# A tokenizer's three convolutions: whole columns in five taps, or even and odd rows with a shared part

**Trace summary.** One profiled execution on the slowest core, in us unless ns is written; L12 is line 12 of the kernel. 1 busy time (PEld: TensorE's weight loads), 2 busy tenths in 40 slices (PEclk: granted clock), 3 DMA queues, 4 the chain that ended last, 5 costly groups with the idle time before them and its releaser, 6 DMA issues. The chain is left out here.

```text
span 3507.3 us, 65230 instructions
## 1 busy us (share of the span) xinstructions
PE 3211.0 (92%) x24288; PEld 2063.1 (59%) x24309; DVE 2108.9 (60%) x4367; ACT 1842.9 (53%) x4234; POOL 964.4 (27%) x976
## 2 busy tenths in 40 slices
PE   6999998999999999998988988999589999988999
PEld 6999986544656555535756553334356666655444
DVE  4666654303545444435956854444599999984777
ACT  1333324556565656555663533334366666664666
POOL 0000000100000000101725712222477777760000
PEclk9999999999999999999999989999799999998999
DMA  2000000000000000000000003221000000002676
GB/s 73 13 15 15 15 1 18 11 1 7 3 4 3 4 3 4 3 4 7 2 9 1 1 23 72 57 55 30 17 17 5 4 5 4 5 1 39 71 70 64
DMA packets 77808, 66.65 MB, mean 19 GB/s; under 512 B 20662, under 2 KB 75032, under 8 KB 77080
## 3 DMA queue, kind: packets, MB, share of 16 engines
q1 hardware_dynamic: 77496, 62.49, 10.4%
HBM read 55.58 MB, written 2.51 MB: 17 GB/s over the span
## 5 line engine op out<-in xcount | busy, mean ns | idle before, releaser
L707 ACT ACTIVATE p_hidden<-p_hid_ps,net_bias 128x344 f32<-128x344 f32 x816 | 382.5, 549 | 227.1 <-PE p_hid_ps L654 168.7
L680 PE MATMUL p_y_ps<-p_hidden,net_down 128*64 128x344 f32 x1632 | 284.8, 467 | 1.7 <-DVE p_hidden L756 1.6
L654 PE MATMUL p_hid_ps<-xn,net_up 64*128 64x344 f32 x1248 | 242.1, 489 | 8.2 <-PEq L316 4.6
L2427 POOL TENSOR_TENSOR p_qt<-p_qt,p_q_sum 97x512 f32<-97x512 f32 (+1 forms) x44 | 46.4, 1055 | 727.6 <-DVE p_q_sum L2381 727.6
L2739 DVE TENSOR_TENSOR p_hid<-p_silu,p_pair_ps 128x344 f32<-128x344 f32 x288 | 134.7, 509 | 173.1 <-PE p_pair_ps L2688 93.6
L2720 ACT ACTIVATE p_silu<-p_pair_ps 128x344 f32<-128x344 f32 x288 | 116.0, 454 | 201.9 <-PE p_pair_ps L2677 201.9
L756 DVE TENSOR_TENSOR p_hidden<-p_hidden,p_row 128x344 f32<-128x344 f32 x384 | 175.5, 514 | 74.2 <-ACT p_hidden L707 50.9
L2855 PE MATMUL p_c_ps<-p_in,p_c1w 128*128 128x126 f32 (+5 forms) x960 | 172.9, 311 | 31.7 <-POOL p_in L2928 31.7
L1899 POOL TENSOR_TENSOR p_rot<-p_rot,p_cross 128x512 f32<-128x512 f32 x128 | 160.5, 1276 | 126.8 <-DVE p_cross L2054 126.8
L680 PEld LDWEIGHTS p_y_ps<-p_hidden,net_down 128*64 128x64 f32 x1632 | 102.7, 136 | 157.5 <-issue 51.9
L1912 POOL TENSOR_TENSOR p_prob<-p_prob,p_total 128x1024 f32<-128x1024 f32 (+1 forms) x128 | 185.6, 1472 | 12.4 <-DVE p_total L2080 12.4
(11 more groups left out here) (442 smaller groups left out, 7953.9 us busy)
## 6 DMA issues: line engine op xcount, KB each, us to landing
p_row<-gated_rows SPq DMA_DIRECT2D x192, 86.0 KB, 2.8
p_row<-mark_rows SPq DMA_DIRECT2D x192, 86.0 KB, 9.9
p_x<-in_tok_x SPq DMA_DIRECT2D x32, 192.0 KB, 2.3
out<-h SPq DMA_DIRECT2D x12, 172.0 KB, 3.5
shared_value_pairs<-shared_values SPq DMA_DIRECT2D x16, 128.0 KB, 2.5
p_swapped<-xn SPq DMA_DIRECT2D x64, 32.0 KB, 1.9
p_c3w<-in_tok_c3w SPq DMA_DIRECT2D x1, 1280.0 KB, 8.7
thirds_fold<-in_L_fold SPq DMA_DIRECT2D x1, 1156.5 KB, 5.2
```

The source lines that it names most:

```text
L654: mm = pe.matmul(hid_ps[k % ring][:, 0:TILE], w_up[half(g), n, :], x[half(g), cols(t)], start=True, stop=not experts or by_rows)
L680: mm = pe.matmul(y_ps[u][half(g), 0:TILE], w_down[:, n, :], hid[k % hidden_ring][:], start=n == 0, stop=last and not experts)
L707: act.activation(hid[k % hidden_ring][:], hid_ps[k % ring][:, 0:TILE], func, bias=b_up[:, n:n + 1]).then_inc(act_done.sem, 1)
```

**Starting point.**

| | before |
|---|---|
| time, median of 3 runs | 3507.95 us (3507.51 to 3509.28) |
| the profiled execution | 3509.07 us, its span 3507.3 us |
| TensorE busy over the span | 3211.0 us (92%) |
| first product of the tokenizer / first product of the phase behind it | 31.70 us / 535.02 us |
| stretch 50 to 300 us: TensorE, VectorE, ScalarE, GpSimd busy | 250.0, 168.6, 82.4, 22.6 us |
| waits for DMA at the start, to | 25.45 us |
| granted clock, whole span / stretch 50 to 300 us | 0.972 / 1.00 |

**Reference program.**

```python
# input x: (64, 128 tokens, 64 joints, 3); the tokens are the channels of the convolutions
x = layernorm(x.reshape(B, 128, 192)).reshape(B, 128, 64, 3)
x = relu(conv2d(x, conv1_w))        # 128 -> 128 channels, 5 x 3 taps, padded: 64 x 3 out
x = layernorm(over joints and width)
x = relu(conv2d(x, conv2_w))        # 128 -> 128 channels, 5 x 2 taps: 64 x 2 out
x = layernorm(...)
x = relu(conv2d(x, conv3_w))        # 128 -> 256 channels, 5 x 2 taps: 64 x 1 out
x = layernorm(over 128)
h = x @ out_w.T + out_b             # 128 -> 64, for each token; a class token is put in front
```

**Change tried.** A step now handles two pairs (4 inputs), and there are 16 steps in place of 32. The 64 joints are split into 32 even and 32 odd rows, and each input's rows have a zero at either end. For each plane and each kernel of the width, the ten half-height products (5 taps on even outputs, 5 on odd) become eight. With weights w0 to w4, two of them (w0+w1 on the odd rows above, w3+w4 on the even rows below) go to a shared accumulator that is added to both halves. The centre tap w2 acts on both halves at once, as one product of double width. Four more (w0, w3, -w1, -w4) act on differences of neighbouring rows. GpSimd computes the differences, gathers the shared parts and now does the last norm's scale and offset. VectorE makes the new weights once, at the start, and adds gathered parts to the sides. conv1 and conv2 have three banks of PSUM each, conv3 and the output one each, all with one buffer in place of two. The first convolution waits for its own weights and no longer for all weights, but GpSimd's first input still waits for all. The layout of the inputs and tables on the host is changed to match.

```diff
-        c1_ps, c2_ps, c3_ps, y_ps = [[ph.ps(f"{n}{r}") for r in two] for n in ("c1", "c2", "c3", "y")]
...
+        c1_ps, c2_ps = ph.ps("c1", (P, 3 * BANK)), ph.ps("c2", (P, 3 * BANK))
+        c3_ps, y_ps = ph.ps("c3"), ph.ps("y")
+        both_sides = (c1_ps[:, 0:1024], c2_ps[:, 0:1024], c3_ps[:, 0:512])
+        shared_cols = (c1_ps[:, 1024:1536], c2_ps[:, 1024:1408], c2_ps[:, 512:768])
+        to_share = (c1_ps[:, 768:1536], c2_ps[:, 1024:1408], c2_ps[:, 512:768])
...
             @block.tensor
             def _(pe):
-                def rows(kh):
-                    j0, j1 = max(0, 2 - kh), min(JOINTS, JOINTS + 2 - kh)
-                    return slice(j0, j1), slice(j0 + kh - 2, j1 + kh - 2)
-
-                def tap(to, weights, src, kh, start, stop):
-                    out_rows, in_rows = rows(kh)
-                    return pe.matmul(to[:, :, :, out_rows], weights, src[:, :, :, in_rows], start=start, stop=stop)
...
+                def taps(k, t, kind, planes, side_at, shared_at, opens, closes):
+                    a, b = planes
+                    n = b - a
+                    x = conv_in[k][t % 2]
+                    whole = rows_of(x[:])
+                    sides = by_side(both_sides[k])[:, side_at:side_at + n]
+                    shared = shared_cols[k][:, shared_at * P:(shared_at + n) * P]
+                    own, made = kinds[k][:, kind], crossed[k][:, kind]
+
+                    def shifted(group, y, s):
+                        return whole[:, group, a:b, y, :, 1 + s:1 + s + half_rows]
+
+                    pe.matmul(sides.rearrange("p n y (b i) -> p (n y b) i", i=half_rows), own[:, 2, :],
+                              x[:, 0, 8 * a:8 * b, 1:1 + half_rows], start=opens[0], stop=False)
+                    for weights, group, y, s, side in (
+                            (own[:, 0, :], 1, 1, -1, 0), (own[:, 3, :], 1, 0, 1, 0),
+                            (made[:, 0, :], 1, 0, 0, 1), (made[:, 1, :], 1, 1, 1, 1)):
+                        pe.matmul(sides[:, :, side, :].rearrange("p n (b i) -> p n b i", i=half_rows), weights,
+                                  shifted(group, y, s), start=False, stop=closes[0] and (side, s) == (1, 1))
+                    to = shared.rearrange("p (n b i) -> p n b i", b=quad, i=half_rows)
+                    pe.matmul(to, made[:, 2, :], shifted(0, 1, -1), start=opens[1], stop=False)
+                    return pe.matmul(to, made[:, 3, :], shifted(0, 0, 1), start=False, stop=closes[1])
 
                 def first(t):
-                    pe.wait_ge(paired.sem, paired.at(t + 1))
+                    pe.wait_ge(diffed[0].sem, diffed[0].at(t + 1))
+                    if t >= 1:
+                        pe.wait_ge(common_read[0].sem, common_read[0].at(t))
+                        pe.wait_ge(joined_made[0].sem, joined_made[0].at(t))
+                    taps(0, t, 1, (2, 4), 2, 2, (True, True), (False, False))
+                    taps(0, t, 4, (1, 2), 0, 0, (True, False), (False, False))
+                    taps(0, t, 3, (0, 1), 1, 1, (False, False), (False, False))
+                    taps(0, t, 2, (2, 3), 1, 1, (False, False), (True, False))
+                    taps(0, t, 0, (1, 2), 2, 2, (False, False), (True, True)).then_inc(conv[0].sem, 1)
...
-                    to, x = bank(c1_ps[t % 2], 4), conv_in[0][t % 2]
-                    for n, kh in enumerate(order):
-                        tap(to[:, 2:4], c1w[:, 3 * kh + 1, :], x[:, 2:4], kh, n == 0, False)
-                        tap(to[:, 0:1], c1_less[:, 1, kh, :], x[:, 1:2], kh, False, False)
-                        tap(to[:, 1:2], c1_less[:, 0, kh, :], x[:, 0:1], kh, False, False)
-                        tap(to[:, 1:2], c1w[:, 3 * kh + 2, :], x[:, 2:3], kh, False, False)
-                        mm = tap(to[:, 2:3], c1w[:, 3 * kh, :], x[:, 1:2], kh, False, n == TAPS_H - 1)
-                    mm.then_inc(conv1.sem, 1)
...
+                    taps(1, t, 2, (1, 2), 3, 2, (True, True), (True, False)).then_inc(lone_made.sem, 1)
+                    taps(1, t, 0, (0, 1), 0, 0, (True, False), (False, False))
+                    taps(1, t, 1, (2, 3), 1, 1, (False, False), (True, True)).then_inc(conv[1].sem, 1)
...
+                            opens, closes = part == 0 and w == 0, part == 1 and w == 1
+                            mm = taps(2, t, 2 * part + w, (w, w + 1), part, part, (opens, opens), (closes, closes))
...
+                pe.wait_ge(derived.sem, derived.at(1))
+                for s in range(steps + 3):
+                    if s < steps:
                         first(s)
+                    if s == 1:
+                        pe.wait_ge(loaded_rest.sem, loaded_rest.at(80))
+                        pe.wait_ge(derived.sem, derived.at(2))
+                    if 1 <= s < steps + 1:
+                        second(s - 1)
                     if s >= 3:
                         turn(s - 3)
+                    if 2 <= s < steps + 2:
+                        third(s - 2)
                     if s >= 3:
                         project(s - 3)
...
             @block.gpsimd
+                def differ(k, t):
+                    x = rows_of(conv_in[k][t % 2][:])
+                    even, odd = x[:, 0, :, 0], x[:, 0, :, 1]
+                    pool.tensor_tensor(x[:, 1, :, 0, :, 1:block_of], odd[:, :, :, 0:block_of - 1],
+                                       even[:, :, :, 1:block_of], ALU.subtract)
+                    pool.tensor_tensor(x[:, 1, :, 1, :, 1:block_of - 1], even[:, :, :, 1:block_of - 1],
+                                       odd[:, :, :, 1:block_of - 1], ALU.subtract).then_inc(diffed[k].sem, 1)
+
+                def first_in(t):
+                    x = conv_in[0][t % 2]
+                    inner = slice(1, block_of - 1)
+                    pool.wait_ge(ready[0].sem, ready[0].at(t + 1))
+                    pool.tensor_tensor(x[:, 0, 24:32, inner], x[:, 0, 0:8, inner], x[:, 0, 8:16, inner],
+                                       ALU.add).then_inc(paired.sem, 1)
+                    pool.wait_ge(paired.sem, paired.at(t + 1))
+                    differ(0, t)
+
+                def second_in(t):
+                    x = conv_in[1][t % 2]
+                    inner = slice(1, block_of - 1)
+                    pool.wait_ge(ready[1].sem, ready[1].at(t + 1))
+                    for w in two:
+                        rows = slice(16 * w, 16 * w + 8)
+                        ins = pool.tensor_tensor(x[:, 0, rows, inner], x[:, 0, rows, inner], x[:, 0, 8:16, inner],
+                                                 ALU.subtract)
+                    ins.then_inc(sided.sem, 1)
+                    pool.wait_ge(sided.sem, sided.at(t + 1))
+                    differ(1, t)
+
+                def third_in(t):
+                    pool.wait_ge(ready[2].sem, ready[2].at(t + 1))
+                    differ(2, t)
+
+                def gather(k, t):
+
+                    c = common[k][t % 2]
+                    sides, shared = c[:, 0:2 * P], c[:, 2 * P:]
+                    lone = shared[:, (3 - k) * P:(4 - k) * P]
+                    pool.wait_ge(common_read[k].sem, common_read[k].at(t + 1))
+                    if k == 1:
+                        pool.wait_ge(lone_read.sem, lone_read.at(t + 1))
+                    if t >= 1:
+                        pool.wait_ge(gathered_made[k].sem, gathered_made[k].at(t))
+                        pool.wait_ge(joined_made[k].sem, joined_made[k].at(t))
+                    pool.tensor_tensor(mixed[k][:], shared[:, 0:2 * P].rearrange("p (n c) -> p n c", c=P),
+                                       lone[:, None, :].to_broadcast([P, 2, P]), ALU.add).then_inc(mixed_made[k].sem, 1)
+                    pool.wait_ge(mixed_made[k].sem, mixed_made[k].at(t + 1))
+                    for n in two:
+                        ins = pool.tensor_tensor(gathered[k][:, n], sides.rearrange("p (y c) -> p y c", c=P),
+                                                 mixed[k][:, n:n + 1, :].to_broadcast([P, 2, P]), ALU.add)
+                    ins.then_inc(gathered_made[k].sem, 1)
+
+                def scale_last(t):
+                    table = lambda m: ln1[:, m:m + 1, :].to_broadcast([P, quad, 128])
+                    pool.wait_ge(centered[3].sem, centered[3].at(t + 1))
+                    pool.tensor_tensor(normed[3][:], normed[3][:], table(0), ALU.mult).then_inc(scaled[3].sem, 1)
+                    pool.wait_ge(scaled[3].sem, scaled[3].at(t + 1))
+                    if t >= 2:
+                        pool.wait_ge(turned.sem, turned.at(t - 1))
+                    pool.tensor_tensor(last[t % 2][:], normed[3][:], table(1), ALU.add).then_inc(ready[3].sem, 1)
+
+                for k in three:
+                    for r in two:
+                        clear_edges(k, r)
+                pool.wait_ge(loaded_rest.sem, loaded_rest.at(80))
+                first_in(0)
+                for s in range(steps + 4):
+                    if 2 <= s < steps + 2:
```

(79 more changed lines are left out.)

333 lines of the change are left out of this document (152 added, 181 removed).

**Forecast.** The prediction took TensorE to bound the tokenizer. Saved products (-91 us), filling and draining (+10) and slow clock after gaps (+7) sum to -74 us, giving 3434 us, range 3410 to 3468.

**Outcome.** The kernel now needs 1.7% less time.

The changed kernel takes 3448.59 us, the median of four runs (3440.6 to 3450.46), against 3507.93 us for the kernel before (3507.51 to 3509.28). The ratio is 0.9825, with a 95% interval from 0.9813 to 0.9837. The time lies in the predicted range (3410 to 3468) and 15 us above the predicted 3434. The gain in the medians is 59.3 us of the forecast 74.

The account below looks back on a forecast made before the run.

Parts of the forecast that it names:

- the layers behind the tokenizer: Work after the tokenizer, from 535.02 us: should just shift, with no change in its own time.
- The steps: TensorE in the tokenizer: 24.4 us a new step, saving 5.7 us a step, 91 us in 16 steps.
- VectorE at about 21 us a step: VectorE in the tokenizer: wider joins, no last scale and offset, about 21 us, within TensorE's 24.4 us.
- The estimate of 12 to 16 us a step: GpSimd in the tokenizer: 17 operations with about 5,700 columns a step, estimated at 12 to 16 us.
- The rival: Tokenizer: GpSimd's strided operations take twice the estimate, its chain becomes the period, over 31 us, about 3530 us; slower 0.05.
- the single PSUM buffers have slack: Tokenizer: conv1's results are read out while conv2 and conv3 run, some 13 us.
- Filling and draining: Tokenizer's start and end: about 10 us more than now, with the first conv1 perhaps 3 us earlier.
- slow clock behind new gaps: TensorE after gaps in the tokenizer: runs slower for a while, another 5 to 8 us, 7 in the sum.
- The first gap: Tokenizer's start: after the first conv1, TensorE waits some 6 us for the second input.

**Why the prediction was right, and by how much each term was off.**

The main cause of the gain is that TensorE, which had no gap in the tokenizer, has fewer columns to stream. Two pairs of inputs took 30.14 us and take 24.68 us; in 16 steps that is 87 us. The wider step alone gives 1.32 us of it (the old ten products with two pairs a step: 28.82 us), the eight products for ten give another 4.58 us, down to TensorE's own 24.24 us, and 0.44 us is given back. The whole kernel gained 59.3 us in the medians where 74 was forecast; the term that missed is the layers behind the tokenizer, below.

**The steps.** The forecast counted products at the pace of the rows: 24.4 us of TensorE time a step, and a saving of 91 us. TensorE's own time is 24.24 us, and the saving was 87 us. Counting columns and pace was sound.

**What sets the step.** The forecast had VectorE at about 21 us a step, so with 3 us to spare. It is busy 22.6 us and waits 1.6 us in its loop with ScalarE, and this loop sets the new step: with two of every seven products left out the step stayed at 24.67 us, and with nothing but VectorE's statistics moved into its wait it fell to 24.24 us. The error was to take VectorE's durations from a trace in which GpSimd was nearly idle. With GpSimd busy 163 of 260 us, in place of 19 to 23, a centering of 192 columns takes 974 ns in place of 374, and VectorE loses 5.4 us a step. That the forecast missed by 1.6 us and not by more is luck. Two pairs cost VectorE 20.0 us in the kernel before (172.90 / 260 x 30.14) and 17.7 us with the old products in the wide step, a saving of half the instructions that the forecast left out. Wider joins add 1.2 us and the moved scale and offset take 1.4 us off, so with the old durations it would have been 17.5 us; the 5.4 us make 22.9, near the 22.6 measured. It cost only 0.44 us a step here because there was that much room; a further saving on TensorE alone brought nothing in the step.

**GpSimd.** The estimate of 12 to 16 us a step was right: 162.8 / 260 x 24.68 = 15.5 us. The rival, that its chain becomes the period, did not come about. Its cost came by another way, through VectorE. That the single PSUM buffers have slack held in the steady state, where TensorE waited only for ScalarE's copy. It did not hold at the start: with the second input prepared early, the gap before the second conv1 was still 4.33 us, for the first results to be joined.

**Filling and draining.** The forecast was 17 us, 10 for the longer steps and 7 for slow clock behind new gaps. The tokenizer's time outside its steps grew from 21 us (503.3 - 32 x 15.07) to 41.5 us (436.4 - 16 x 24.68), and it started 3.5 us earlier: 17 us net. The first gap was forecast at 6 us and was 6.31. The largest, 10.6 us, was an order of instructions that had been right in the steady state; another order in the last step alone brought the tokenizer's end forward by 9 us. The forecast had no such term, so that its 17 us came out exactly is in part luck.

**The layers behind.** This is the term that was wrong. The forecast let them shift with no change. The tokenizer ended 70.4 us earlier, near the forecast's 74, but the median fell by 59.3 us: some 11 us was lost behind it (9 us by the ratio of 0.9825), in instructions that are the same. In seven of eight profiles of kernels with the new tokenizer and nothing left out the later layers took 2980.8 to 2987.7 us, in the eighth 2974.2, and in both of the kernel before 2972.3 and 2972.4. In all eight, 4 to 10 us are gone by the end of the first attention layers (913 to 919 us from the tokenizer's end in place of 908.7). The mean granted clock in that stretch was 0.98 or 0.97, in place of 0.99, with short falls in stretches where the kernel before had 1.00. The new products are not needed for it: the old products in the wide step lost 4 us there and 10 us in all. Nor is the new step: idle work of 1.5 us put behind the tokenizer of the kernel before, which also made TensorE's gap there longer, cost 8 us in the median (3 to 9 us by the ratio's interval). What sets off the falls, the place in time or the gap ahead of these layers, stays open. The longest profile (2987.7 us) lost 6 us of its time elsewhere, in its last 300 us, where VectorE waited 14 us more for DMA rows than in the shortest; why is open too.

**What to carry to other kernels.**

When work moves to GpSimd, price VectorE's operations on SBUF anew: take their durations from a stretch in which GpSimd is as busy as it will be. When a change shortens what the busiest engine does, ask at once how far under it the next loop lies, and test it by leaving out some of that engine's work; a step that does not move names another limit. When steps get wider, write the last steps in their own order. Don't expect a gain in one stage to arrive whole at the end: compare medians, and read the later stages in more than one profile.

**What the runs showed of the hardware that was not expected.**

- A float32 product with a 128x128 weight matrix took 0.22 us at 64 columns as at 128: halving the columns gained nothing.
- VectorE's centering of 192 float32 columns took 374 ns beside an idle GpSimd, and 974 ns on average (366 to 1427) beside a busy one. In one step four centerings of 128 columns took 1.08 us while GpSimd waited, and the next four 1.88 us while it worked. Operations with an input in PSUM and the statistics kept their time.
- Layers that were not changed took 2972 to 2988 us, with a mean granted clock of 0.99 (before) or 0.98 and 0.97 (changed and variants) in their first 910 us. A delay of 1.5 us ahead of them cost 8 us in the median of the kernel (3 to 9 us by the ratio's interval).
